# ALiBi bias of the attention scores: from ScalarE's exponential to a VectorE pass with a table

## What was changed

A table `rbig` with `rbig[p, c] = p + 384 - c` comes from the host into SBUF. For each key tile VectorE reads a slice of 512 columns of it, multiplies by the head's slope, adds the scores from PSUM and writes 512 f32 columns into `tbuf`, which has two buffers by tile. ScalarE takes the exponential of `tbuf` in one instruction per tile, without a bias. The scores bank is now released by the VectorE pass (`fm_act`) and no longer by the exponential (`e_kt`). VectorE's masks of the diagonal tiles move into its loop over tiles, one tile behind the new pass.

```diff
+              sync.dma_start(rbig[:], c_rbig.ap()).then_inc(S["c_ld"], 16)
...
                           def S_mm(kt):
                               gs = cumS[it] + kt
                               if gs >= 2:
-                                  t.wait_ge(S["e_kt"], gs - 1)
+                                  t.wait_ge(S["fm_act"], 64 + gs - 1)
...
                           for kt in range(km):
                               gs = cumS[it] + kt
-                              sc.wait_ge(S["s_kt"], gs + 1)
+                              sc.wait_ge(S["fm_act"], 64 + gs + 1)
...
-                              for ql in range(4):
-                                  qsub = qg * 4 + ql
-                                  if kt > qsub:
-                                      continue
-                                  delta = kt - qsub - 1
-                                  ins = sc.activation(
-                                      ebuf[:, it % 2, kt * 512 + ql * 128:kt * 512 + (ql + 1) * 128],
-                                      psS[gs % 2][:, ql * 128:(ql + 1) * 128], AF.Exp,
-                                      bias=jtab[:, (gr * 4 + hl) * 32 + 32 + delta:
-                                                (gr * 4 + hl) * 32 + 33 + delta])
-                              ins.then_inc(S["e_kt"], 1)
+                              r = kt - 4 * qg
+                              c0 = max(r, 0) * 128
+                              sc.activation(
+                                  ebuf[:, it % 2, kt * 512 + c0:(kt + 1) * 512],
+                                  tbuf[:, gs % 2, c0:512], AF.Exp).then_inc(S["e_kt"], 1)
...
           def _(v):
+              v.wait_ge(S["c_ld"], 16 * 8)
               for it in range(ITS):
...
+                  for kt in range(km):
+                      gs = cumS[it] + kt
+                      v.wait_ge(S["s_kt"], gs + 1)
+                      if gs >= 2:
+                          v.wait_ge(S["e_kt"], gs - 1)
+                      cc0 = 384 - 128 * kt + 512 * qg
+                      v.scalar_tensor_tensor(tbuf[:, gs % 2, :], rbig[:, cc0:cc0 + 512],
+                                             slopes_bc[:, hd:hd + 1], psS[gs % 2][:],
+                                             ALU.mult, ALU.add).then_inc(S["fm_act"], 1)
+                      if kt - 1 - 4 * qg >= 0:
+                          do_mask(kt - 1 - 4 * qg)
+                  do_mask(3)
                   v.wait_ge(S["z_fin"], it + 1)
                   v.reciprocal(izb[:, it % 2, :], ps_z[:]).then_inc(S["rz"], 1)
```

More of the change, by code:

```diff
@@ L53, in build @@
     c_diagkeep = nc.dram_tensor("c_diagkeep", [128, 128], BF16, kind="ExternalInput")
+    c_rbig = nc.dram_tensor("c_rbig", [128, 4480], F32, kind="ExternalInput")
     y_out = nc.dram_tensor("y", [T, D], F32, kind="ExternalOutput")
@@ L483, in phase2 @@
           nc.sbuf_tensor("p2_cc", [128, 4, 8], F32) as ccol,
+          nc.sbuf_tensor("p2_rb", [128, 4480], F32) as rbig,
+          nc.sbuf_tensor("p2_tb", [128, 2, 512], F32) as tbuf,
           nc.psum_tensor("p2_s0", [128, 512], F32) as ps_s0,
@@ L650, in _ @@
                               gs = cumS[it] + kt
-                              sc.wait_ge(S["s_kt"], gs + 1)
+                              sc.wait_ge(S["fm_act"], 64 + gs + 1)
                               if kt == 0 and it >= 2:
                                   sc.wait_ge(S["pv_fin"], it - 1)
-                              ins = None
-                              for ql in range(4):
-                                  qsub = qg * 4 + ql
-                                  if kt > qsub:
-                                      continue
-                                  delta = kt - qsub - 1
-                                  ins = sc.activation(
-                                      ebuf[:, it % 2, kt * 512 + ql * 128:kt * 512 + (ql + 1) * 128],
-                                      psS[gs % 2][:, ql * 128:(ql + 1) * 128], AF.Exp,
-                                      bias=jtab[:, (gr * 4 + hl) * 32 + 32 + delta:
-                                                (gr * 4 + hl) * 32 + 33 + delta])
-                              ins.then_inc(S["e_kt"], 1)
+                              r = kt - 4 * qg
[3 more added lines that the diff above has]
+                                  tbuf[:, gs % 2, c0:512], AF.Exp).then_inc(S["e_kt"], 1)
                           if it % 32 >= 1:
@@ L674, in _, with do_mask @@
                   km = kmax[it]
[L675 to L678, removed]
+                  hd = it // 8
+                  def do_mask(r):
+                      kt2 = 4 * qg + r
+                      gs2 = cumS[it] + kt2
+                      v.wait_ge(S["e_kt"], gs2 + 1)
                       if r > 0:
-                          edge2(v, v.memset(ebuf[:, it % 2, kt * 512:kt * 512 + r * 128], 0.0))
-                      v.tensor_tensor(ebuf[:, it % 2, kt * 512 + r * 128:kt * 512 + (r + 1) * 128],
-                                      ebuf[:, it % 2, kt * 512 + r * 128:kt * 512 + (r + 1) * 128],
+                          edge2(v, v.memset(ebuf[:, it % 2, kt2 * 512:kt2 * 512 + r * 128], 0.0))
+                      v.tensor_tensor(ebuf[:, it % 2, kt2 * 512 + r * 128:kt2 * 512 + (r + 1) * 128],
+                                      ebuf[:, it % 2, kt2 * 512 + r * 128:kt2 * 512 + (r + 1) * 128],
                                       diagkeep[:], ALU.mult).then_inc(S["m_kt"], 1)
                       v.wait_ge(S["m_kt"], 4 * it + r + 1)
+                  for kt in range(km):
[10 more added lines that the diff above has]
+                  do_mask(3)
                   v.wait_ge(S["z_fin"], it + 1)
@@ L1228, in host_consts @@
         "c_identbf": np.eye(128, dtype=np.float32).astype(BF),
+        "c_rbig": (np.arange(128)[:, None] + 384.0 - np.arange(4480)[None, :]).astype(np.float32),
         "c_identf": np.eye(128, dtype=np.float32),
```

## The program it belongs to

```python
D_MODEL, NUM_HEADS, D_HEAD = 2048, 16, 128       # x: (8, 4096, 2048)
scores = jnp.einsum('bhqd,bhkd->bhqk', q, k) * SCALE
rel = (pos[None, :] - pos[:, None])              # key - query
scores = scores + rel[None, None] * alibi_slopes[None, :, None, None]
scores = jnp.where(causal_mask[None, None], -jnp.inf, scores)
attn = jnp.maximum(jax.nn.softmax(scores, axis=-1), 1e-10)
attended = jnp.einsum('bhqk,bhkd->bhqd', attn, v)
```

## The kernel as it stood

| | |
|---|---|
| time, median of 2 runs | 12854.01 us (12756.44 to 12951.59) |
| profiled execution, time | 12975.66 us |
| its span, slowest core | 12974.0 us |
| spans of the cores | 12708.7 to 12974.0 us |
| busy over the span: PE, DVE, ACT | 72%, 31%, 31% |
| exponentials (L660) | 8448, busy 2312.7 us, idle before them 989.8 us |
| products of the normalization (L690) | 2304, busy 1398.1 us |
| granted TensorE clock, 4000 to 6000 us | 0.62 |

### Profiler output for the unedited kernel

The page is one execution under the profiler, slowest core; times in us unless marked ns, Lnnn a source line. Parts: engine busy times, 40 slices in busy tenths (PEclk is TensorE's granted clock), DMA queues, the critical chain, the costliest instruction groups (busy, mean ns, idle before and its releaser), DMA issues. The chain is left out here.

```text
span 12974.0 us, 131028 instructions; the slowest of 8 cores (12708.7 to 12974.0 us)
## 1 busy us (share of the span) xinstructions
PE 9403.2 (72%) x46665; PEld 4197.1 (32%) x46665; DVE 4081.5 (31%) x5015; ACT 3997.5 (31%) x10520; POOL 651.6 (5%) x1061
## 2 busy tenths in 40 slices
PE   0498999116666666666656699534999999999998
PEld 0333344001112112111211288422444444444443
DVE  0101000545555554555455444564011011011001
ACT  0412211015555545555555434333011011010010
POOL 0011111000000000000000000120000000000000
PEclk9587788556566556666666799656999999999999
DMA  9733222760000000000000134578354444444444
GB/s 115 246 108 107 102 93 100 258 210 9 8 8 34 7 9 34 9 8 8 34 8 9 47 124 127 201 268 263 146 172 169 148 170 170 151 173 169 150 168 146
DMA packets 369587, 1453.64 MB, mean 112 GB/s; under 512 B 96370, under 2 KB 129346, under 8 KB 296258
## 3 DMA queue, kind: packets, MB, share of 16 engines
q0 software_dynamic: 185888, 954.28, 22.8%
q1 hardware_dynamic: 178466, 457.41, 10.3%
q10 hardware_dynamic: 4608, 33.56, 0.7%
HBM read 1224.93 MB, written 287.31 MB: 117 GB/s over the span
## 5 line engine op out<-in xcount | busy, mean ns | idle before, releaser
L660 ACT ACTIVATE p_eb<-p_s,jtab 128x128 bf16<-128x128 f32 x8448 | 2312.7, 383 | 989.8 <-PE p_s L589 989.1
L600 PE MATMUL p_z<-p_eb,ones_bf 128*128 128x512 bf16 x2304 | 1258.0, 546 | 962.6 <-ACT p_eb L660 557.4
L589 PE MATMUL p_s<-p_q,p_kg 128*128 128x512 bf16 x2304 | 1314.0, 581 | 494.6 <-DMA p_q<-QS 494.6
L377 PE MATMUL p_mm<-p_fm,p_wt 128*128 128x512 bf16 x6144 | 1561.0, 426 | 87.3 <-ACT p_ev L453 76.7
L690 DVE TENSOR_TENSOR p_eb<-p_eb,p_iz 128x512 bf16<-128x512 bf16 x2304 | 1398.1, 683 | 13.7 <-DVE p_iz L686 0.5
L1083 PE MATMUL p_f<-p_xn,p_w 128*128 128x512 bf16 x5632 | 1243.1, 384 | 144.8 <-ACT p_sg L1135 112.2
L1113 PE MATMUL p_f<-p_sg,p_w 128*128 128x512 bf16 x5632 | 1217.0, 379 | 9.4 <-DVE p_sg L1162 8.9
L1099 PE MATMUL p_f<-p_xn,p_w 128*128 128x512 bf16 x5632 | 1216.9, 379 | 6.7 <-ACT p_sg L1135 6.7
L600 PEld LDWEIGHTS p_z<-p_eb,ones_bf 128*128 128x128 bf16 x2304 | 236.4, 103 | 2522.4 <-issue 2522.4
L377 PEld LDWEIGHTS p_mm<-p_fm,p_wt 128*128 128x128 bf16 x6144 | 655.4, 107 | 991.4 <-issue 823.3
L1162 DVE TENSOR_TENSOR p_sg<-p_f,p_sg 128x512 bf16<-128x512 f32 x352 | 243.4, 692 | 2120.0 <-PE p_f L1099 2120.0
(11 more groups left out here) (130 smaller groups left out, 6116.5 us busy)
## 6 DMA issues: line engine op xcount, KB each, us to landing
p_w<-W1T POOLq DMA_DIRECT2D x88, 2048.0 KB, 9.8
p_w<-W2T POOLq DMA_DIRECT2D x88, 2048.0 KB, 9.7
p_w<-W3T POOLq DMA_DIRECT2D x128, 1408.0 KB, 6.3
p_gb<-w SPq DMA_DIRECT2D x120, 1024.0 KB, 5.3
p_wt<-IPT SPq DMA_DIRECT2D x192, 512.0 KB, 3.2
q_w<-w POOLq DMA_DIRECT2D x88, 1024.0 KB, 7.1
q_w<-w POOLq DMA_DIRECT2D x16, 2816.0 KB, 17.9
p_x<-x ACTq DMA_DIRECT2D x32, 1024.0 KB, 5.3
```

The costliest lines, as they stand in the source:

```text
L377: ins = t.matmul(mmb[E % 4][:], wtile[:, gidx % 2, kc * 128:(kc + 1) * 128], xnfm[:, Q % 2, kc * 1024 + half * 512: kc * 1024 + half * 512 ...
L589: t.matmul(psS[gs % 2][:], kgsb[:, hl * T + kt * 128:hl * T + (kt + 1) * 128], qbuf[:, it % 2, :], start=True, stop=True).then_inc(S["s_kt ...
L600: ins = t.matmul(ps_z[:], ones_bf[:], ebuf[:, it % 2, kt * 512:(kt + 1) * 512], start=(kt == 0), stop=(kt == km - 1))
L660: ins = sc.activation(ebuf[:, it % 2, kt * 512 + ql * 128:kt * 512 + (ql + 1) * 128], psS[gs % 2][:, ql * 128:(ql + 1) * 128], AF.Exp, bia ...
```

## Forecast, written ahead of the run

VectorE's normalization in series with a longer ring was taken to bound attention: 2304 tiles x 2.12 us + 128 iterations x 7 us = 5780 us, some 1350 above 4433. Forecast 14100 us, range 13700 to 14500.

## Measured

New time over old: 1.1315, so slower.

| | before | after |
|---|---|---|
| median of the runs timed together | 13025.9 us (10 runs, 12756.44 to 13729.67) | 14659.92 us (11 runs, 14451.16 to 15404.39) |
| span of the profiled execution, slowest core | 12974.0 us | 14413.4 us |
| attention stage, first to last reciprocal, on that core | 4433 us | 6038 us |
| granted TensorE clock in that stage | 0.63 | 0.56 |

The kernel became slower by a ratio of 1.1315, 95% interval 1.1171 to 1.1459. In some executions of either kernel the cores of one half of the chip, or of both, ran at a lower TensorE clock and some per cent longer; the ratio leaves these out, the medians do not. The cores of an execution agree closely on the attention stage: it takes 6031 to 6041 us on the eight cores of the profiled execution after, 4404 to 4433 us before. The loss is there: 6038 - 4433 = 1605 us.

The account below looks back on a forecast made before the run.

Parts of the forecast that it names:

- The direction: Whole kernel: forecast slower with chance 0.94, within 2% 0.03, faster 0.03.
- the order: Attention stage, VectorE: the next iteration's passes start only after this iteration's normalization, about 24.4 us at 28 tiles, now in series.
- the ring: Attention tile loop: with VectorE's pass and one handoff added, two tiles take 2.75 us, 1.37 per tile, no gain.
- its handoff: Tile loop: one more handoff between engines, added with VectorE's new pass, some 0.15 us by estimate.
- The rival to the forecast: Attention stage: normalization stays hidden, ScalarE's one pass bounds; 0.5 us per tile saved, about 11700 us; faster given 0.03.
- One premise: Kernel before, attention stage: VectorE's normalization, about 24.4 us at 28 tiles, lies beside the next iteration's exponentials.
- the total: Whole kernel after the change: 14100 us, range 13700 to 14500.
- The stage: Attention, first to last reciprocal: 2304 x 2.12 + 128 x 7 = 5780 us, some 1350 above the 4433.
- The time per tile: Attention stage: 1.37 + 0.605 (product) + 0.139 (maximum) = 2.12 us for each of 2304 tiles.
- the fixed part: Attention stage: about 7 us per iteration, 128 times, for the reciprocal, the last Z and the masks.
- the products with V hide behind the normalization: Attention stage, TensorE: products with V add no time of their own, since the normalization covering them is already summed.
- The base: Whole kernel before the change: 12750 us, to which the forecast's loss of some 1350 us was added for 14100.

## Review

### Why the prediction was right in its mechanism and wrong in its number

The forecast was slower by some 1350 us, to 14100 us with at most 14500; the median came out at 14660, the ratio at 1.13. The direction and the mechanism were right, the size of the loss and the range were not.

**The main cause of the loss has two halves, each shown by itself.** The attention stage went from 4433 to 6038 us, 1605 us more. First the order: in the changed kernel VectorE stands between scores and exponential, and since it works through its program in order, the passes of an iteration wait until the last iteration has been normalized. With this order alone put into the kernel before, by one wait, the stage went from 4433 to 5249 us: 816 of the 1605 us. Second the ring, in which each step waits for the one ahead of it: scores matmul, pass, exponential, sum over keys (Z), scores matmul two tiles on. The change puts the pass, its handoff and the masks of the diagonal tiles into it. With the normalization left out of both kernels, so that the order costs next to nothing, the stage was still 867 us longer with the new pass (5066 against 4199). 816 + 867 = 1683 is 78 us more than the whole, so the halves add up to within 5%.

**The ring, right to 0.05 us.** Forecast 2.75 us for two tiles, measured 2.80. The saving on ScalarE (one exponential of 0.63 us for four pieces that take 2.17 / 2 = 1.09 us) is real, and is paid back with interest by the pass and its handoff, the time from the end of one engine's instruction to the start of the next engine's (forecast 0.15 us by estimate; the exponential starts 0.09 us behind the end of the pass). The Trainium skill, "ScalarE: Activation LUTs", section "Rules for kernel authors", budgets about 0.3 us per activation with a bias column plus 0.83 ns per element: by estimate 0.41 us for one of the four pieces, 1.6 us for the four. The trace agrees for one piece (mean 383 ns) and not for the four, which overlap and take 1.09 us; so the saving is smaller than that sum would promise. As for the pass, the Trainium skill, "VectorE: DVE Perf Modes", section "Mode 1× (REGULAR) — the baseline", says that f32 and PSUM operands run at one result per cycle, at the 0.96 GHz of its Specifications about 0.53 us for 512 columns, an estimate. The trace agrees in so far as the pass takes no less: 0.746 us alone, 0.785 us apart in a row.

**The order, right for all but the short iterations.** The rival to the forecast held the normalization hidden, with ScalarE's one pass as the bound. The trace refutes both parts: ScalarE sits idle 3499.0 us for the new pass, and behind an iteration of 16 tiles the first pass follows the normalization without a gap, though its scores have been there for 7.3 us (4361.0 to 4368.3). One premise was not whole: the forecast took the normalization of the kernel before as hidden, but left out there it saved 234 us.

**The step that failed is the total.** It has two mis-sized terms, both too small. Either error alone would have left the median within the range; together they put it past the end.

(1) The stage: forecast 5780 us, measured 6038. The time per tile and the fixed part hold: from reciprocal to reciprocal an iteration of 32 tiles takes 72.9 us and one of 12 tiles 29.9, where the forecast's terms give 71.7 and 29.4; the slope is 2.15 us per tile where 2.12 was forecast. What the sum left out stands at the short iterations. The step "the products with V hide behind the normalization" holds only if that is long enough. Behind an iteration of 4 tiles it isn't, since the products then due are those of 32 tiles. Timeline of the changed kernel there:

```profile
4628.13 8.59 PE L548 MATMUL p_a<-p_eb,p_vt 128*128 128x512 bf16 x32
4628.44 3.36 DVE L698 RECIPROCAL p_iz<-p_z 128x512 f32<-128x512 f32 x1 [0.83 <-PE p_z L604]
4631.90 2.50 DVE L702 TENSOR_TENSOR p_eb<-p_eb,p_iz 128x512 bf16<-128x512 bf16 x4
4634.51 0.69 DVE L706 TENSOR_SCALAR p_eb<-p_eb 128x2048 bf16<-128x2048 bf16 x1
...
4640.72 0.59 PE L593 MATMUL p_s<-p_q,p_kg 128*128 128x512 bf16 x2 [4.00 <-DMA p_q<-QS]
4641.27 1.40 DVE L691 SCALAR_TENSOR_TENSOR p_tb<-p_rb,slopes_bc,p_s 128x512 f32<-128x512 f32 x2 [6.07 <-PE p_s L593]
```

VectorE waits 6.07 us, first for TensorE's products and then, for 4.00 of them, for the load of the queries. This comes in 12 of the 16 heads; in the first head of each group of four no products of 32 tiles are due at that place. The interval of 8 tiles takes 27.9 us on average in the 12 and 21.3 in the 4: 12 x 6.6, about 80 us. The other omission is the preparation of a group of heads (transposes of V), three times within the stage: those intervals are 79.9, 79.2 and 88.4 us where the same interval elsewhere is 36.3, together 139 us. 80 + 139 = 219 of the missing 258 us. The rest is small: 0.03 us more per tile, some 69 us, less some 36 us that the sum counts and that lie outside the first and the last reciprocal. The preparation was there before too (77.3, 76.5, 83.5 us); the 4433 us contain it, and they were compared with a sum that left it out.

(2) The base: 14100 - 1350 = 12750 us was taken as the time before, below the 12854 us of its own table and near the lowest run, while the median of ten runs is 13025.9. That is 276 us. Outside the attention stage the cores of all six profiled executions took between 8296 and 8576 us, in changed and unchanged kernels alike; a base of 12750 leaves 8317 us for that part, near the shortest. Both terms together, 258 + 276, are 534 of the 560 us by which the median missed the forecast.

**What stays open.** Within the ring's 867 us no run separates the masks from the clock. At the same length of the scores matmul a tile without a mask goes from 1.20 to 1.40 us, which is an estimated 1792 x 0.20 = 358 us; the steps between diagonal tiles, 1.93 us each with the masks ahead of the next pass in VectorE's order and 1.25 in the kernel before, account for 260. How much of this TensorE's clock is worth, granted 0.57 for 0.64, was not measured.

### What to carry to other kernels

Before a pass is moved to a less busy engine, ask what else stands in that engine's program order: work that was hidden because its engine was free of the main loop comes into series with it the moment the engine joins the loop. A loop in which every engine has idle time is a ring of handoffs; there a step's saving must exceed the pass and the handoff that it adds, and an earlier release of a buffer helps only where an engine's program order makes use of it: here scores made two tiles ahead instead of one took 1299 us off the stage, a part of it through TensorE's clock, which rose with it. Check a mean per iteration at the shortest iterations, where what hides behind what changes over, and compare a sum of terms with a measured stage only when both contain the same things.

### What the runs showed of the hardware

The kernel before has two paces. Timeline of the kernel before in an iteration of 32 tiles in which the matmuls became short:

```profile
6753.15 0.63 PE L589 MATMUL p_s<-p_q,p_kg 128*128 128x512 bf16 x1
6753.80 0.38 PE L600 MATMUL p_z<-p_eb,ones_bf 128*128 128x512 bf16 x1
6753.88 26.68 ACT L660 ACTIVATE p_eb<-p_s,jtab 128x128 bf16<-128x128 f32 x103 [0.22 <-PE p_s L589]
6754.08 0.38 PE L589 MATMUL p_s<-p_q,p_kg 128*128 128x512 bf16 x1
```

With scores matmuls of 0.38 us, TensorE at its upper level of 2.4 GHz (granted clock 0.99 from 6753 to 6780 us), the exponentials run without a break, 4 x 26.68 / 103 = 1.04 us per tile; with 0.63 us, at 1.2 GHz (granted clock 0.50 from 4224 to 4232 us), the ring shows and it is 1.20. In the changed kernel the mean scores matmul in the stage is 622 ns, so it hardly left the lower level; with TensorE making the scores two tiles ahead of the sum instead of one, and the same work on every engine, the mean is 461 ns and the granted clock in the stage 0.73 for 0.56. That the order of instructions alone can move a stage between the two levels was not in the forecast.
